# Filler matrix products on TensorE during its waits, and a later start for GpSimd's expert halves, in a two-layer convolution and mixture-of-experts kernel

## What was changed

TensorE gets a helper that multiplies the f16 identity with itself, repeated to 512 columns, into a PSUM bank that nobody reads then. Such products are issued in attention's last chunks, in the later three norms, between the steps of both choices of experts (each waits for that step's semaphore), around mixing and the later steps of the convolution, and through routing. Two semaphore counts become finer: mixing's ScalarE copies and the products with the one-hot matrices now count singly. In ffn0 the hidden products of two experts move behind steps of the choice. GpSimd waits for the first gates to be split before its first expert half.

```diff
--- before.py
+++ after.py
@@ -220,6 +220,8 @@
         ln_var, ln_dev, std_rdy, scale_rdy = [sem(s) for s in ("ln_var", "ln_dev", "std_ready", "scale_ready")]
 
         LD_SMALL, C_OUT, LD_F0 = 15 * 16, 16 * 16, 3 * 16
+
+        VEC = (17, 49)
         XD = {1: 2, 2: 2 + 4, 3: 2 + 4 + 2}
         HL = {0: 0, 3: NG}
 
@@ -243,7 +245,7 @@
         ld_rt, st_init, st_rows, gathered = sem("ld_routing"), sem("st_init"), sem("st_rows"), [sem(f"gathered{n}") for n in range(4)]
         added = [sem("added_even"), sem("added_odd")]
         dst_rdy, kcol_set, ld_back, sum_rdy = sem("dst_ready"), sem("kcol_set"), [sem(f"ld_back{n}") for n in range(4)], sem("sum_ready")
-        first_in = sem("first_in")
+        first_in, ob_rdy = sem("first_in"), sem("one_hots_ready")
         pick_rdy, rank_rdy, exp_rdy, map_in, map_rdy, row_rdy, gate_rdy, tp_rdy, xb_rdy = [sem(n) for n in (
             "picks_ready", "ranks_ready", "experts_ready", "map_in", "map_ready", "rows_ready", "gate_ready",
             "tp_ready", "xb_ready")]
@@ -437,6 +439,26 @@
 
         @block.tensor
         def _(pe):
+            def awake(n, to=7):
+
+
+                for _ in range(n):
+                    pe.matmul(bank(to), ident[:], ident[:].unsqueeze(1).broadcast_to([P, 4, P]), start=True, stop=True)
+
+            def awake_steps(first, last, n, to):
+
+                for step in range(first, last + 1):
+                    pe.wait_ge(vec, step)
+                    awake(n, to)
+
+            def awake_norm(L, first):
+                for g in range(first, NG):
+                    pe.wait_ge(ln_xc, NG * L + g + 1)
+                    awake(3 if g < NG - 1 else 1)
+                for g in range(NG):
+                    pe.wait_ge(ln_var, NG * L + g + 1)
+                    awake(1)
+
             def norm_transposes():
                 pe.wait_ge(ld_small, LD_SMALL)
                 for g in range(NG):
@@ -448,12 +470,14 @@
                     mm.then_inc(ln_tp, 1)
 
             def norm_transposes_f32(L):
+                awake_norm(L, 0 if L == 3 else 2)
                 for g in range(NG):
                     pe.wait_ge(ln_xn, NG * L + g + 1)
                     for j in range(2):
                         src = xc[:, 4 * g + 2 * j:4 * g + 2 * j + 2, :].rearrange("p j c -> p (j c)")
                         mm = pe.transpose(bank(g)[:, j * P:(j + 1) * P], src, identF[:])
                     mm.then_inc(ln_tp, 1)
+                    awake(1)
 
             def logits(n):
                 pe.wait_ge(xs_hi, NG * (2 if n == 0 else 4))
@@ -649,6 +673,17 @@
                             n += 1
                     if j % 8 == 7:
                         mm.then_inc(proj_rdy, 1)
+                    if j == 7:
+
+                        pe.wait_ge(std_rdy, 8)
+                        awake(8)
+                        pe.wait_ge(o_read, 8)
+                        awake(2)
+                        pe.wait_ge(o_hi, 8)
+                        awake(4)
+                awake(2)
+                pe.wait_ge(x_rdy, 2)
+                awake(2)
 
             def ffn0():
                 logits(0)
@@ -703,13 +738,21 @@
                             mm.then_inc(fin_rdy, 1)
 
                 pe.wait_ge(ld_f0, LD_F0)
-                for t in range(4):
-                    hidden(t)
+                hidden(0)
+                hidden(1)
+                awake_steps(VEC[0], VEC[0] + 8, 1, 5)
+                hidden(2)
+                awake_steps(VEC[0] + 13, VEC[0] + 15, 1, 5)
+                pe.wait_ge(cw_hi, 1)
+                awake(1, 5)
+                pe.wait_ge(cw_hi, 2)
+                awake(1, 5)
                 pe.wait_ge(cws_rdy, 2)
                 for f in range(2):
                     mm = pe.transpose(bank(5).bitcast(F16)[:, f * P:(f + 1) * P],
                                       cws[:, f, :, :, :, :].rearrange("p r s j e -> p (r s j e)"), ident[:])
                 mm.then_inc(ct_rdy, 1)
+                hidden(3)
                 pe.wait_ge(sel_rdy, 1)
                 pe.wait_ge(f0_rdy, 1)
                 for t in range(16):
@@ -746,7 +790,10 @@
                                        PCTW[:, m, :, :].rearrange("p b l -> p (b l)")[0:64], start=True, stop=True)
                 mm.then_inc(b_rdy, 1)
 
-                pe.wait_ge(sx_act, 1)
+                awake(2)
+                for n in range(8):
+                    pe.wait_ge(sx_act, n + 1)
+                    awake(2 if n < 7 else 0)
                 pe.wait_ge(sx_dve, 1)
                 for mb in range(4):
                     for m8 in range(8):
@@ -774,6 +821,7 @@
                                            start=(n == 0), stop=(n == 1))
                     mm.then_inc(d_rdy, 1)
 
+                awake(3, 4)
                 pe.wait_ge(yt_in, 4)
                 for og in range(8):
                     for r in range(2):
@@ -797,9 +846,7 @@
 
             def ffn1():
                 logits(1)
-
-
-
+                awake_steps(VEC[1], VEC[1] + 10, 1, 5)
                 pe.wait_ge(pick_rdy, 1)
                 pe.wait_ge(ld_rt, 48)
                 pe.matmul(bank(6)[:, 0:(NT + 1) * 8], tri, picked, start=True, stop=False)
@@ -810,11 +857,22 @@
                                    stop=(j == NT - 1))
                 mm.then_inc(rank_rdy, 1)
 
+                awake_steps(VEC[1] + 12, VEC[1] + 35, 1, 5)
+                for n in range(4):
+                    pe.wait_ge(ob_rdy, n + 1)
+                    awake(2 if n < 3 else 8, 5)
                 pe.wait_ge(map_in, 1)
                 for c in range(32):
                     mm = pe.matmul(bank(7)[:, 0:4 * NBLK], OR[:, :, c], OBX[:, :, :, c].rearrange("p v b -> p (v b)"),
                                    start=(c == 0), stop=(c == 31))
                 mm.then_inc(map_rdy, 1)
+                awake(2, 5)
+                pe.wait_ge(row_rdy, 1)
+                awake(3, 5)
+                pe.wait_ge(gate_rdy, 1)
+                awake(2, 5)
+                pe.wait_ge(dst_rdy, 1)
+                awake(3, 5)
                 pe.wait_ge(exp_rdy, 1)
                 pe.wait_ge(w2_rdy, 2)
                 pe.wait_ge(st_done, 16)
@@ -1018,8 +1076,7 @@
                 act.wait_ge(b_rdy, 1)
                 act.wait_ge(sx_zero, 1)
                 for n in range(8):
-                    ins = act.copy(*mixing(n))
-                ins.then_inc(sx_act, 1)
+                    act.copy(*mixing(n)).then_inc(sx_act, 1)
                 for mb in range(4):
                     act.wait_ge(c_rdy, mb + 1)
                     act.copy(Z3[:, 8 * mb:8 * mb + 8, 32:96],
@@ -1131,6 +1188,7 @@
                 pool.tensor_scalar(PRI[n][:, :, b, :], pctr, pmask[:, 2 * n + b:2 * n + b + 1], None,
                                    ALU.mult).then_inc(pri_rdy, 1)
 
+            pool.wait_ge(cws_rdy, 2)
             for n in range(16):
                 pool.wait_ge(st_hi, n + 1)
                 half = W13[64:P, n % 8, n // 8, :]
@@ -1316,6 +1374,7 @@
                     dve.tensor_copy(tile_logits(0), lbank(1, 0)[:, 0:64].rearrange("p (a e) -> p a e", e=8)).then_inc(lg_read, 1)
                 dve.wait_ge(lg_read, 2 * n + 2)
                 link(dve.tensor_reduce(m1[:], lg, AX_X, ALU.max))
+                assert steps[0] == VEC[n]
                 dve.tensor_tensor(ex, lg, wide8(m1[:]), ALU.subtract).then_inc(ex_in, 1)
                 yield
                 iw = idxw.unsqueeze(1).broadcast_to([P, NT, 8])
@@ -1467,7 +1526,7 @@
                 shape = [P, NBLK, 32]
                 link(dve.tensor_tensor(OB, numbers[:, 0:NBLK, :], blk_h.unsqueeze(1).broadcast_to(shape), ALU.is_equal))
                 for v, a in enumerate((row_id, gate2h, gate2l, second)):
-                    dve.tensor_tensor(OBX[:, v, :, :], OB, a.unsqueeze(1).broadcast_to(shape), ALU.mult)
+                    dve.tensor_tensor(OBX[:, v, :, :], OB, a.unsqueeze(1).broadcast_to(shape), ALU.mult).then_inc(ob_rdy, 1)
                 ins = dve.tensor_tensor(OR, numbers, pos_h.unsqueeze(1).broadcast_to([P, P, 32]), ALU.is_equal)
                 ins.then_inc(map_in, 1)
                 row_lo(3)
```

## What the kernel has to compute

```python
# x: (2, 32, 32, 64): 2048 tokens of 64 channels
x = x + _L0_conv_ref(_ln_c(x), ...)   # window attention: scores normalised by mean and deviation
t = _to_tokens(x)
t = t + _L0_ffn_ref(_ln_t(t), ...)    # 8 experts, each on every token, weighted by the two largest gates
x = _from_tokens(t, x)
x = x + _L1_conv_ref(_ln_c(x), ...)   # DFT, Legendre, mixing of channels per mode, and back
t = _to_tokens(x)
t = t + _L1_ffn_ref(_ln_t(t), ...)    # 8 experts of 682 hidden, silu gating, top two
x = _from_tokens(t, x)
...
def _L0_ffn_ref(x, gate_w, gate_b, W1, b1, W2, b2):
    ...
    probs = jax.nn.softmax(xf @ gate_w + gate_b, axis=-1)
    top2_vals, top2_idx = jax.lax.top_k(probs, 2)
    cw = jnp.zeros((N, Ee), dtype=xf.dtype).at[jnp.arange(N)[:, None], top2_idx].add(top2_vals)
    # out = sum over experts of cw[:, e] * (gelu(xf @ w1[e] + b1[e]) @ w2[e] + b2[e])
...
def _L1_ffn_ref(x, router_w, w1, w2, w3):
    ...
    topk_probs, topk_idx = jax.lax.top_k(jax.nn.softmax(flat @ router_w.T, axis=-1), TOP_K)
    topk_probs = topk_probs / (jnp.sum(topk_probs, axis=-1, keepdims=True) + 1e-09)
    # out = sum over the two experts of gate * ((silu(x @ w1[e].T) * (x @ w3[e].T)) @ w2[e].T)
```

## Baseline

| what | value |
|---|---|
| median of 3 runs | 400.08 us (398.4 to 402.18) |
| profiled execution | 397.53 us, of which the span of the core is 395.7 us |
| PE busy | 293.1 us (74%) |
| VectorE (DVE) busy | 269.8 us (68%) |
| ScalarE (ACT) busy | 215.8 us (55%) |
| GpSimd (POOL) busy | 169.9 us (43%) |
| chain that ended last | PE 64%, DVE 16%, issue 6%, DMA 5%, ACT 5% |
| TensorE clock granted, 40 equal slices, tenths | 9999988999995559999659975555699999999995 |

### One profiled run, no edit

One profiled execution on the slowest core, in us unless ns is written; L12 is line 12 of the kernel. 1 busy time (PEld: TensorE's weight loads), 2 busy tenths in 40 slices (PEclk: granted clock), 3 DMA queues, 4 the chain that ended last, 5 costly groups with the idle time before them and its releaser, 6 DMA issues.

```text
span 395.7 us, 13247 instructions
## 1 busy us (share of the span) xinstructions
PE 293.1 (74%) x5303; PEld 200.7 (51%) x5303; DVE 269.8 (68%) x576; ACT 215.8 (55%) x423; POOL 169.9 (43%) x129
## 2 busy tenths in 40 slices
PE   0279969998955979885646855126899999999960
PEld 0255656554633522221546834113887878787840
DVE  3784863689996665558550244893598989898963
ACT  3555716666743667676551514400477777777750
POOL 5300055058530156789500140002477777777640
PEclk9999988999995559999659975555699999999995
DMA  4203775643005289940002600002111111111105
GB/s 156 51 4 70 149 216 107 145 133 108 5 3 184 108 327 407 421 174 2 0 3 73 232 0 2 0 0 113 41 32 43 36 41 43 38 36 41 35 16 161
DMA packets 31177, 37.19 MB, mean 94 GB/s; under 512 B 20964, under 2 KB 23524, under 8 KB 29716
## 3 DMA queue, kind: packets, MB, share of 16 engines
q1 hardware_dynamic: 28628, 32.55, 25.1%
q0 software_dynamic: 2496, 3.84, 3.2%
HBM read 29.33 MB, written 7.14 MB: 92 GB/s over the span
## 4 chain that ended last, share of the span: by engine, by line
PE 64%; DVE 16%; issue 6%; DMA 5%; ACT 5%; SPq 3%; POOL 2%; POOLq 0%; DVEq 0%; ACTq 0%
PE ps L851 17%; PE ps L862 5%; PE ps L509 5%; PE ps L477 3%; PE ps L760 3%; PE ps L590 2%; PE ps L815 2%; PE ps L622 2%; DMA arena<-in_w 2%; PE ps L603 2%; PE ps L773 2%; PE ps L550 2%; PE ps L463 2%; PE ps L455 2%; PE ps L863 2%
## 5 line engine op out<-in xcount | busy, mean ns | idle before, releaser
L851 PE MATMUL ps<-arena 128*128 128x128 f16 x936 | 76.0, 228 | 2.1 <-issue 2.0
L1061 ACT ACTIVATE arena<-ps 128x384 f32<-128x384 f32 x78 | 38.2, 490 | 52.2 <-PE ps L851 49.9
L851 PEld LDWEIGHTS ps<-arena 128*128 x936 | 55.5, 100 | 12.9 <-issue 4.5
L1161 POOL DMA_INDIRECT arena<-rows_x,arena x39 | 38.4, 985 | 53.9 <-DVE arena L1486 42.1
L1523 DVE TENSOR_TENSOR arena<-ps,arena 128x384 f32<-128x384 f32 x78 | 43.3, 555 | 11.0 <-ACT arena L1061 8.7
L1173 POOL DMA_INDIRECT parts<-arena x39 | 39.2, 1005 | 21.3 <-DVE arena L1512 14.6
L1111 POOL TENSOR_TENSOR arena<-arena 128x1024 f32<-128x1024 f32 x8 | 23.0, 2890 | 56.0 <-DMA arena<-c_dram 56.0
L1508 DVE TENSOR_TENSOR arena<-arena 128x384 f16<-128x384 f32 x78 | 43.0, 551 | 0.1
L1137 POOL TENSOR_TENSOR arena<-arena 64x768 f16<-64x768 f32 x16 | 26.2, 1646 | 30.8 <-ACT arena L985 30.7
L1047 ACT CAST arena<-arena 128x384 f16<-128x384 f32 x78 | 39.2, 503 | 0.2 <-DVE arena L1523 0.2
L862 PE MATMUL ps<-arena 128*128 x234 | 38.0, 227 | 1.0 <-DVE arena L1508 0.7
(11 more groups left out here) (203 smaller groups left out, 595.1 us busy)
## 6 DMA issues: line engine op xcount, KB each, us to landing
arena<-in_wc SPq DMA_DIRECT2D x8, 1024.0 KB, 9.4
arena<-in_w SPq DMA_DIRECT2D x16, 384.0 KB, 6.4
c_dram<-arena SPq DMA_DIRECT2D x32, 128.0 KB, 2.9
arena<-c_dram SPq DMA_DIRECT2D x16, 256.0 KB, 4.4
arena<-in_w SPq DMA_DIRECT2D x1, 1536.0 KB, 6.8
arena<-in_numbers SPq DMA_DIRECT2D x1, 1024.0 KB, 6.1
rows_x<-arena SPq DMA_DIRECT2D x1, 1024.0 KB, 3.9
arena<-parts SPq DMA_DIRECT2D x8, 128.0 KB, 2.6
```

The source lines that it names most:

```text
L851: mm = pe.matmul(bank(2 * w + half)[:, c * P:(c + 1) * P], wt.rearrange("p a n -> p (a n)"), xb[b % 2][:, i * P:(i + 1) * P], start=(i == ...
L1061: act.activation(s32[half], bank(half)[:, 0:HALF], ACT.Silu).then_inc(s_rdy, 1)
L1161: pool.indirect_dma_start(xg[b % 4], None, rows_x, bass.IndirectOffsetOnAxis(ap=row_i[:, b:b + 1], axis=0)).then_inc(gathered[b % 4], 16)
```

## Expected

The prediction took TensorE's half clock after every long wait, on the chain that sets the end, as the bound. Its terms summed to about 16 us gained, less 1 to 2 us for late fillers: 385 us, range 378 to 394.

## On the chip

The kernel now needs 1.2% less time.

The changed kernel took 393.76 us (median of 4 runs, 393.08 to 395.54) against 399.24 us (median of 4 runs, 398.08 to 402.18) for the kernel before. The ratio is 0.9875 with a 95% interval of 0.9832 to 0.9919, so between 3.2 and 6.7 us were gained. The profiled execution of the changed kernel took 393.71 us, its span 391.7 us against 395.7 us before.

What follows compares the result with a forecast made beforehand.

Steps and rivals of the forecast that it cites:

- up to the end of the first experts: Projection, norm transposes, logits and choice before and in ffn0: of 6.2 us gained, only about 3 arrive at ffn0's end.
- convolution: transposes, transforms, last products: In the convolution, outside mixing: half clock on these products costs some 3 us.
- convolution: mixing: In the convolution: a clock of 0.84 over 13 us of mixing costs about 2.1 us.
- transposes, logits, ranks of the second experts: In ffn1: full clock on transposes, logits and ranks gives 2.7 us.
- map products: Routing's 32 products, 9.08 us: could give 4.5 us, capped near 3.5 because the gather also needs the rows' store.
- first expert blocks: Expert blocks after routing: the first ones at full clock give 2 us.
- GpSimd's wait: 2.8 us off the choice: First choice: the wait removes VectorE's slowdown beside GpSimd, about 2.8 us, but the next weight loads start later.
- The rival that the forecast named: Whole kernel: too sparse fillers take twice as long before critical work, delayed GpSimd stretches loads: about 405 us; slower, chance 0.03.

## Review

### Why the gain was right in its direction and a third of its size

The forecast said that the fillers would hold TensorE's clock through its waits and that the work behind each wait would then take about half: some 16 us in all, less 1 to 2 us for fillers that end late. The first half held: the mean granted clock rose from 0.855 to 0.945. The second half held only where the products were paced by the clock and lay on the chain that sets the end. Between the same points of the two profiled executions, the parts of the forecast came out so:

| part | forecast, us | measured, us |
|---|---|---|
| up to the end of the first experts | 3 | 2.7 |
| convolution: transposes, transforms, last products | 3 | 2.8 |
| convolution: mixing | 2.1 | 0.75 |
| convolution: step after mixing | not in the sum | -4.1 |
| transposes, logits, ranks of the second experts | 2.7 | 1.9 |
| map products | 3.5 | 0.05 |
| first expert blocks | 2 | 1.2 |

So of the 11 us that are missing, 4.1 went in a step that the forecast did not count at all, 3.5 in the map products and 1.4 in mixing. That 393.76 us still lies inside the forecast's range (378 to 394) is owed to the width of the range, not to the sum.

**The main cause of the gain** is TensorE work behind waits that is paced by the clock and lies on the chain: the second half of attention's projection went from 2.76 to 1.59 us, the logits from 3.61 to 1.96 us in both choices, the last products of the convolution from 5.38 to 3.69 us, and the first blocks gave 1.2 us. These came close to the forecast. With GpSimd's wait alone the kernel took 399.8 us against 399.27 before, and with the fillers but without that wait 393.17 us, so the fillers brought all of it. The finer semaphore counts and the hidden products that were moved came with them in every run; their own share was not measured.

**One step that failed: the map products "could give 4.5", capped near 3.5 us.** They took 9.08 us before, at clock 0.50 throughout, and 9.03 us after, and they follow each other about every 277 ns whether the granted clock is 1.00 or 0.50. Extra products of the same size followed each other every 69 ns where nothing was read with gaps between the elements, the same with 64-byte steps in the weights alone, and every 263 to 276 ns with those steps in the moving operand. The map is paced by the reading of its moving operand. The profile before held the hint, in the chain of the first expert blocks, also at half clock:

```profile
278.92 2.56 PE ps L851 x24
```

These are 24 products of 128 columns, 107 ns each, so 156 columns would be 130 ns at that rate, and the map needed 277. The Trainium skill (SBUF — State Buffer, section "Door 1: The DMA port swizzle") says that each access that crosses to a new 16-byte line pays a penalty; the moving operand here agrees (69 against 263 ns), the weights' load does not show it. During this slow reading the clock fell from 1.00 to 0.50 though the trace shows TensorE busy all the time, so the fillers right behind the map took 0.42 us each.

**Another step that failed: a clock of 0.84 over 13 us of mixing "costs about 2.1 us".** Mixing at full clock took 12.50 us instead of 13.25, though its busy time fell by about 2 us; without the fillers around it, at a mean clock of 0.80, it took 12.33 us. At full clock TensorE stops after every 128 recorded products, mostly for 1.46 to 1.73 us, in which it waits for no other engine, so that starts lie 3.45 to 3.73 us apart. What it gets faster, it waits longer. The instructions themselves come too late: the eight profiled kernels have 27 such stops in mixing and the step after it, and each ended 1.2 to 1.5 us after a packet of 16 KiB on a DMA queue for instructions had ended. The Trainium skill (Runtime: NRT & Kernel Launch, section "Instruction fetch mechanics") describes blocks of 16 KiB or 256 instructions, which agrees with 128 products and their 128 weight loads; it also calls the fetch hidden by the issue rate, and there the measurement differs. The other half of the forecast for the convolution, 3 us for the transposes, transforms and last products, was right (2.8 us).

**The term that was missing is the step after mixing**, put at nothing and 4.1 us longer than before. The same stop fell into a worse place there: in the changed kernel it came 28 products into that step while 2.8 MB of weights and routing tables were being loaded and lasted 2.38 us; behind it the granted clock fell to 0.50 (1.00 again from 222 us on), and the remaining 100 products took 7.61 us. Before, all 128 took 7.62 us without a stop. With those loads moved away the stop was 0.46 us, the products took 6.06 us at clock 1.00, the step 8.30 instead of 11.78 us, and the kernel 390.37 instead of 393.76 us. The loads delay the fetch: without them the packet of instructions started 1.1 to 1.6 us after TensorE had resumed from the stop before, and 3.4 to 4.1 us after it in all five profiled kernels with fillers that kept the loads there. They do not slow the products: without the fillers of the second choice and routing, the loads were there too (DMA share 0.47), the clock behind the stop was 1.00, and the 100 products took 6.06 us. Without the convolution's fillers around mixing and before its last two steps the kernel took 391.96 us, no slower: there they earn nothing as things stand.

**GpSimd's wait: 2.8 us off the choice, which with 3.4 us from the work before it makes 6.2 us, and of these "only about 3" arrive at the end of the first experts.** Both sides of the trade were seen. With the wait the two slow products fell from 1.78 and 1.55 us to 0.29 and 0.23; the first load that waits for GpSimd came 8.3 instead of 7.1 us after the logits; the loads set the end of the stage. The 2.7 us that arrived are thus those gained up to the logits (2.9 us), and the wait added nothing: without it the stage was over 1 us shorter than in any profiled kernel that has both fillers and wait, though the kernel's time (393.17 us) shows no measurable difference. The Trainium skill (GPSIMD Engine Reference, section "8. Key points") has GpSimd and VectorE contend for shared SBUF interfaces where VectorE reads two SBUF operands; the slow products do read two, and the trace agrees in that they end just after GpSimd does (at 138.81 and 140.63 us, GpSimd's instructions at 138.67 and 140.55 us).

**The blocks and small parts.** The first two blocks ran at clock 1.00, 1.85 and 1.69 us of products instead of 2.77 and 2.69, but then TensorE stood 0.44 us until VectorE had finished its work on the first block, so 1.2 us arrived instead of 2. The ranks gave nothing: VectorE's own steps fill the 18.0 us from the logits' end to the map in both kernels, and in them it never waits for the ranks' products. These did not get faster either (1.13 and 1.14 us; the clock had fallen to 0.50 from 242.5 to 249.3 us). The rival that the forecast named was fillers too sparse to hold the clock, with loads stretched in the first experts; that products could be paced by something else than the clock, or that faster mixing could run into the loads behind it, it did not consider.

### What to carry to other kernels

Holding TensorE's clock pays for exactly the work that the clock paces and that lies on the chain. Before counting half of a stage's time as gain, compare its time per product with that of a product of the same shape at the other clock, and look for a stepped moving operand or for stops at a fixed count of products. A faster stage also shifts where those stops and the data loads fall on each other; a load that can be issued a stage earlier is worth moving first (here 3.4 us by the medians, against 5.5 for the whole change).

### What the runs showed of the hardware that was not expected

- A 64-byte step in the moving operand (f16, 156 columns) made products about four times as long, 263 instead of 69 ns from start to start; the same step in the weights alone cost nothing (2.35 and 2.38 us for 32).
- With such operands TensorE counts as busy without a gap, and the granted clock still fell from 1.00 to 0.50, at 263 us in the changed kernel and again beside the extra products.
- Small products (64 columns, f32) at full clock outrun the fetch of their instructions: 128 take 1.99 us, and the next begin 3.45 to 3.73 us after the first, or 5.8 to 6.35 us beside data loads.
